# Stores issued by SyncE, one-hots of stage B by ScalarE, half a bias product, an earlier turn, and the deviation applied to the column table

## The chip, the cores and the metric

The kernel runs on one core of one Trainium2 chip. The metric is the device time of one execution in microseconds (us). A core has five engines that take their instructions from streams of their own and meet by semaphores: TensorE (PE, with its weight loads PEld), VectorE (DVE), ScalarE (ACT), GpSimd (POOL) and SyncE (SP). ACT, SP and POOL can issue DMAs. A change of under about 0.3%, 14 us, can't be told from none.

## The reference, cut to what matters

x holds 100,000 nodes with 64 features; 50,000 edges go from src to dst, sorted by dst, each with a type (0 to 7) and a weight. Four message-passing layers follow, each with a layer norm, a ReLU and a residual sum.

```python
h = jnp.maximum(_layernorm(x), 0.0)
x = x + sage(sage(h))                 # neigh = segment_sum(h[src], dst) * deg_inv; relu(h @ W_self + neigh @ W_neigh + b), twice
h = jnp.maximum(_layernorm(x), 0.0)
x = x + segment_sum(h[dst], src)      # the edges the other way round
h = jnp.maximum(_layernorm(x), 0.0)
x = x + relu(sum_r segment_sum(where(type == r, h[src] @ weight[r], 0), dst) + h @ self_loop_w.T)
h = jnp.maximum(_layernorm(x), 0.0)
x = x + segment_sum(h[dst] * edge_weight[:, None], src)
```

## The kernel before

The nodes are cut into 196 blocks of 512 rows (128 partitions, C = 4 columns, 64 features: a tile of 128x256, 128 KB). The program has a part ahead (weights, then `place_edges`, which sorts the edges by block in two orders, and does the first layer's norm and dense product), and five stages, each a call of `phase`, with a barrier between them.

- A: gathers rows of Y0 (the first layer's neighbour product) for the edges, sums them by block, divides by the degree, adds S0, applies ReLU and multiplies by the second layer's weights with the bias: stores Y1 and S1, two tiles a slot.
- B: gathers Y1, sums, adds S1, ReLU, adds x: stores X1.
- C: gathers X1 and norms the gathered rows (`edge_norm`), sums, adds X1: stores X2 and the normed H4.
- D: gathers H4, multiplies by the weights of the edge's type (`relational`), sums, adds H4's own product, ReLU, adds X2: stores X3.
- E: as C with the edge weight and without the norm behind: stores out.

Gathers: 49 groups (NG) of G = 8 chunks of 128 rows, 392 indirect DMAs a stage from POOL into `far`, 64 of its 65 columns.

Sums: work goes by slots, of which `iters` x 4 = 208 run in A, B, D and E and 204 in C. A slot is one block with up to two chunks of edges. For each, `place` (128x3x128, one-hots by row) is made by VectorE (L861) or, for the stages in `BY_ACT`, by ScalarE (`placing`, L758 three `Abs` into `apart` and L763 one `Relu`), and `spread` (L870) is the gathered rows times `hot`, the one-hots of the four columns. TensorE multiplies them (`front`, L699) and VectorE adds the carry of a block with several slots (`add_up`, L934). In E `hot` also holds the edge weight.

Order: every engine runs its own list of steps, `steps(eng, [(stage, ahead), ...])`, written out by hand. In iteration n of its loop an engine does each stage of its list, in that order, for slot n + ahead; four slots are one turn of the hardware loop, and U = 4 is the number of buffers of each tile. An engine that waits in a step has all its later steps waiting behind. `pair` steps run once for two chunks, `group` steps once for 8 chunks (four slots).

- SP: fetches the tile of S, H or x for a slot (`fetch_block`, L654; 5 slots ahead in A and B for S, 8 for H in D; x 4 ahead in B, 5 in D, 8 in C and E). In D alone it also stores (`store`, L628 reads the block's number from SBUF, L635 issues). At the end it waits for all landings (`land`).
- ACT: in A `activate` (L810), `evacuate` (L804) and the stores of Y1 and S1 (L632, one block number for both); in B only the store; in C `root`, `squares`, `placing`, `edge_squares`, `edge_root`, the store of X2 (2 ahead), and `store_normed` (L645: in every second slot two stores of H4, which wait for `normed`); in E `placing`, the two edge steps and the store.
- DVE: in C and E the rows of a group are normed in `edge_sum` (L880), `edge_centre` (L885), `edge_variance` (L890), `edge_invert` (L896) and `edge_scale` (L901: ReLU and the factor 1/deviation on the 128x512 rows, in place). `spreading` waits for `edge_scaled`.
- PE: in A `product` (L719, the bias as a product of ones3 with a 3x512 bf16 row, then L721, two fp32 products, recorded as four), `turn` (L712) and `front`; in D `transpose` (13 ahead), `front` (5), `multiply` (12), `turn` (6); ScalarE copies the turned tile (`evacuate`, L804).
- POOL: the gathers (L672).

Of the kernel before, what the change touches and what calls it, by code (L numbers as in the profile page):

```python
# [6 lines left out]
C, K, U = 4, 3, 4  # L7
# [19 lines left out]
BY_ACT = ("C", "E",)  # L27
# [457 lines left out]
def phase(nc, io, keepers, tag, a, rows_of, h_of, x_of, weights, bias, x_to, h_to,  # L485
          degrees=False, weighted=False, relational=False, sage=False, norm=True, edge_norm=False, chained=False):

    with ExitStack() as ctx:
# [67 lines left out]
        if edge_norm:  # L556
            edge_total, edge_centred, edge_squared, edge_varied, edge_rooted, edge_inverse, edge_scaled = (
                sem(q(n)) for n in ("edge_total", "edge_centred", "edge_squared", "edge_varied", "edge_rooted", "edge_inverse", "edge_scaled"))
# [90 lines left out]
        def _(sp):  # L649
            def fetch_block(t, dst, arrived, used, first_only=False):  # L650
                def stage(n, u, r):
# [8 lines left out]
                       *([(store(sp), 0)] if relational else [])])  # L660
            if relational:
                land(sp, stored, n_out, 0)
# [19 lines left out]
        def _(pe):  # L682
# [32 lines left out]
            def product(n, u, r):  # L715
                until(pe, turn_out[u], r + 1)
                v, c = before(u, r, 2)
                until(pe, mixed[v], c)
                nc.tensor.matmul(ps_mix[u % 2][:, :], keepers["ones3"][:, :], keepers[bias][:, :], start=True, stop=False, skip_group_check=True)  # L719
                for j in range(2):  # L720
                    mm = nc.tensor.matmul(ps_mix[u % 2][:, j * 256:(j + 1) * 256], turned[:, u % 2, j, :],  # L721
                                          keepers[weights][:, :, :, :].rearrange("p c s d -> p (c s d)"), start=False, stop=(j == 1), skip_group_check=True)
                mm.then_inc(product_made[u], 1)
# [21 lines left out]
            if relational:  # L745
                steps(pe, [(transpose, 13, "pair"), (front, 5), (multiply, 12, "pair"), (turn, 6)])
            elif bias:
                steps(pe, [(product, 1), (turn, 2), (front, 5)])
            else:
                steps(pe, [(front, 5)])  # L750

        @block.scalar
        def _(act):
# [35 lines left out]
            def edge_squares(g):  # L789
                until(act, edge_centred, g + 1)  # L790
                act.sem_inc(taken, 1)
                until(act, edge_varied, g)
                nc.scalar.activation(edge_sq[:, :, :], far[:, bass.ds(g * G + 1, G), 0:D], ACT.Square).then_inc(edge_squared, 1)  # L793
# [20 lines left out]
            if relational:  # L814
                steps(act, [(kinds_evacuate, 13, "pair"), (evacuate, 6), (receive, 12, "pair"), *([(placing, 7)] if by_act else [])])
            elif norm:
                steps(act, [(root, 1), (squares, 2), (placing, 7), *of_edges, (store(act), 2), (store_normed(act), 0)])
            elif bias:
                steps(act, [(activate, 1), (evacuate, 2), *([(placing, 7)] if by_act else []), (store(act), 0)])
            elif sage:  # L820
                steps(act, [*([(placing, 7)] if by_act else []), (store(act), 0)])
            else:
                steps(act, [(placing, 7), *of_edges, (store(act), 2)])
            if chained:
                land(act, stored, 1, 2)
                if norm:
                    land(act, h_stored, 1, 0)
            elif not relational:
                land(act, stored, n_out, 0)

        @block.vector
        def _(dve):
# [65 lines left out]
            def edge_scale(g):  # L898
                until(dve, edge_inverse, g + 1)
                rows = far[:, bass.ds(g * G + 1, G), 0:D]  # L900
                v.scalar_tensor_tensor(out=rows, in0=rows, scalar=0.0, in1=edge_st[:, 0, 3, :].unsqueeze(2).to_broadcast([128, G, D]),  # L901
                                       op0=ALU.max, op1=ALU.mult).then_inc(edge_scaled, 1)
# [280 lines left out]
```

## Time and profile before

Three runs: 4757.09 us in the median (4745.98 to 4758.61). The profiled execution took 4764.02 us, its span from first to last instruction is 4762.2 us, and TensorE's granted clock was 0.874 of full speed in the mean.

| stage | from, to (us) | length | stores on | fetches a slot on SP |
|---|---|---|---|---|
| weights, edges, first layer | 0, 1142 | 1142 | ACT, POOL | |
| A | 1142, 1785 | 643 | ACT, two a slot | 1 |
| B | 1785, 2474 | 689 | ACT, one | 2 |
| C | 2474, 3316 | 842 | ACT, two | 1 |
| D | 3316, 4155 | 839 | SP, one | 2 |
| E | 4155, 4762 | 607 | ACT, one | 1 |

How to read it: busy time counts only the records of work; the issuing of DMAs, register work and waits are not in it. A row of "ACTq" or "SPq" in a timeline is such an issue, and its duration is that of the issue, not of the transfer. "idle before <-issue" means that the engine waited for nothing that the profile shows. A tile's view gives the first and last start of each group, and a stage's pace follows from these and the count.

### The profile page before, as it was taken

To read this page: it belongs to the slowest core of one execution; us is meant where nothing else is said; L and a number is where in the kernel's file an instruction comes from. 1 tells how busy PE (TensorE), PEld (TensorE's weight loads), DVE (VectorE), ACT (ScalarE), POOL (GpSimd) and SP (SyncE) were. 2 spreads that over 40 slices of the span, in tenths; PEclk is the share of its full clock that TensorE was granted. 3 is DMA by queue.
4 is the path that set the end of the run, shared out by engine and by line. 5 is a ranking of instruction groups with operands and counts; after the bars stand their busy time and mean duration, and the time that the engine had idled before them with its cause. 6 is when DMAs were issued, how large, how long until landed. Compare 5 with 4: busy or idle time off the path is not lost. (4 is left out here: it accounts for less than half of the span.)

```text
span 4762.2 us, 96046 instructions
## 1 busy us (share of the span) xinstructions
PE 3403.8 (71%) x16137; PEld 2469.3 (52%) x16137; DVE 3514.3 (74%) x9598; ACT 1459.8 (31%) x3623; POOL 3077.8 (65%) x2754
## 2 busy tenths in 40 slices
PE   4888888812999994555545656565899999657777
PEld 3444444411777773333334444443788888545556
DVE  6888888832999986877877888886677777556665
ACT  1222222200333220000005555554333333156666
POOL 2777777777777707888837777300888881077772
PEclk9777777755999997988888898988999999979999
DMA  1222222201555544555543444333344443334444
GB/s 41 90 94 85 91 93 85 85 11 44 159 159 159 160 136 116 147 142 143 145 122 105 125 126 124 111 103 100 99 126 124 126 125 109 101 92 123 121 121 116
DMA packets 536419, 533.48 MB, mean 112 GB/s; under 512 B 107794, under 2 KB 485906, under 8 KB 536340
## 3 DMA queue, kind: packets, MB, share of 16 engines
q1 hardware_dynamic: 255284, 252.16, 17.6%
q10 hardware_dynamic: 193248, 214.52, 12.8%
q0 software_dynamic: 87808, 66.01, 8.0%
q14 instruction: 61, 0.50, 0.0%
q8 instruction: 18, 0.29, 0.0%
HBM read 288.61 MB, written 243.70 MB: 112 GB/s over the span
## 5 line engine op out<-in xcount | busy, mean ns | idle before, releaser
L672 POOL DMA_INDIRECT far<-X,edges x784 | 836.2, 1067 | 509.2 <-POOLq L48 270.8
L672 POOL DMA_INDIRECT far<-Y,edges x784 | 919.5, 1173 | 357.3 <-issue 227.1
L672 POOL DMA_INDIRECT far<-H,edges x392 | 516.3, 1317 | 414.7 <-POOLq L48 295.4
L699 PE MATMUL B_ps_sum<-B_spread,B_place 128*128 128x256 f32 x1278 | 378.6, 440 | 312.2 <-issue 147.6
L152 POOL DMA_INDIRECT placed_dst<-load,row x392 | 401.7, 1025 | 189.6 <-issue 119.3
L699 PEld LDWEIGHTS B_ps_sum<-B_spread,B_place 128*128 128x128 f32 x1278 | 258.1, 216 | 432.6 <-issue 256.6
L152 POOL DMA_INDIRECT placed_src<-load,row x392 | 402.6, 1027 | 119.5 <-issue 119.5
L351 DVE SCALAR_TENSOR_TENSOR junk<-iota,blk,acc 128x208 f32<-128x208 f32 x784 | 333.5, 426 | 155.8 <-PE acc L213 133.7
L699 PE MATMUL A_ps_sum<-A_spread,A_place 128*128 128x260 f32 x1278 | 318.0, 385 | 155.3 <-DVE A_spread L870 154.2
L696 PE MATMUL C_ps_sum<-C_xb,ident 128*128 128x256 f32 x418 | 160.8, 470 | 356.2 <-DVE C_spread L870 229.7
L699 PE MATMUL C_ps_sum<-C_spread,C_place 128*128 128x256 f32 x1254 | 358.0, 429 | 0.0
L699 PE MATMUL E_ps_sum<-E_spread,E_place 128*128 128x256 f32 x1278 | 331.1, 398 | 0.0
L699 PEld LDWEIGHTS A_ps_sum<-A_spread,A_place 128*128 128x128 f32 x1278 | 227.9, 192 | 181.8 <-issue 154.4
L699 PE MATMUL D_ps_sum<-D_spread,D_place 128*128 128x256 f32 x1278 | 313.1, 381 | 0.0
L696 PEld LDWEIGHTS C_ps_sum<-C_xb,ident 128*128 128x128 f32 x418 | 71.9, 213 | 447.6 <-issue 446.9
L193 PE MATMUL rows<-w_sage,turned 128*128 128x256 f32 x784 | 302.0, 522 | 0.0
L211 PE MATMUL acc<-block_hot,not_before 128*128 128x208 bf16 x782 | 230.3, 310 | 94.7 <-DVE junk L351 85.7
L699 PEld LDWEIGHTS C_ps_sum<-C_spread,C_place 128*128 128x128 f32 x1254 | 271.3, 216 | 46.7
L696 PE MATMUL E_ps_sum<-E_xb,ident 128*128 128x256 f32 x426 | 148.3, 431 | 184.2 <-DVE E_spread L870 144.2
L699 PEld LDWEIGHTS E_ps_sum<-E_spread,E_place 128*128 128x128 f32 x1278 | 257.6, 202 | 39.7
L912 DVE TENSOR_TENSOR D_by_kind<-far,D_kind 128x512 f32 (+1 forms) x196 | 135.6, 692 | 187.2 <-PE D_ps_kind L732 168.0
L758 ACT ACTIVATE E_apart<-iota,base 128x128 f32<-128x128 f32 x645 | 211.8, 391 | 144.6 <-issue 143.7
(247 smaller groups left out, 7881.6 us busy)
## 6 DMA issues: line engine op xcount, KB each, us to landing
D_hb<-H SPq DMA_DIRECT2D x216, 128.0 KB
E_xb<-X SPq DMA_DIRECT2D x216, 128.0 KB
A_hb<-S SPq DMA_DIRECT2D x213, 128.0 KB
B_hb<-S SPq DMA_DIRECT2D x213, 128.0 KB
D_xb<-X SPq DMA_DIRECT2D x213, 128.0 KB
B_xb<-in_x SPq DMA_DIRECT2D x212, 128.0 KB
C_xb<-X SPq DMA_DIRECT2D x212, 128.0 KB
out_x<-E_agg ACTq DMA_DIRECT2D x210, 128.0 KB
```

Of the source, the lines that this page charges most:

```text
L152: nc.gpsimd.indirect_dma_start(out=io["tab"][a], out_offset=bass.IndirectOffsetOnAxis(ap=row[:, a, t:t + 1], axis=0), in_=load[a][:, t, :] ...
L193: mm = nc.tensor.matmul(out[:, k * 256:(k + 1) * 256], turned0[:, 2 * q + k, :], keepers["sage0"][:, :, :, :].rearrange("p c s d -> p (c s ...
L211: nc.tensor.matmul(acc[a][:, 0:NBP], not_before[:, :], hot[a][:, (c - 1) % G, :], start=False, stop=True, skip_group_check=True)
L351: v.scalar_tensor_tensor(out=junk[a][:, :], in0=iota[:, :], scalar=blk[a][:, bass.ds(t, 1)], in1=acc[a][:, 0:NBP], op0=ALU.is_equal, op1=A ...
L672: nc.gpsimd.indirect_dma_start(out=far[:, c + 1, 0:D], out_offset=None, in_=io[rows_of][0:NB * BLK, :], in_offset=bass.IndirectOffsetOnAxi ...
L696: nc.tensor.matmul(p[:, 0:W], ident[:, :], xb[:, u, :], start=True, stop=False)
L699: mm = nc.tensor.matmul(p[:, 0:sums], place[:, u, k, :], rows.rearrange("p c d -> p (c d)"), start=(k == 0 and not relational and not chai ...
L758: d = nc.scalar.activation(apart[:, u % 2, k, :], iota[:, 0:128], ACT.Abs, bias=base[:, bass.ds(n, 1), k:k + 1].rearrange("p a k -> p (a k)"))
L912: v.tensor_tensor(by_kind[:, u % 2, :, :].rearrange("p k (r d) -> p k r d", d=D), far[:, bass.ds(m * 2 + 1, 2), 0:D].unsqueeze(2).to_broad ...
```

## The change

- `store` and `store_normed` are taken out of ScalarE's lists and put at the end of SyncE's, in A, B, C and E, with the same leads (2 for X2 and out in C and E, 0 else), and `land` for them too.
- `BY_ACT` gets "B": ScalarE makes B's `place`.
- `product` in A: the two products by the weights come first, the bias product last and for half the columns only (those of S1; Y1's part of the bias row is zero).
- D: `turn` 7 slots ahead for 6, `evacuate` 7 for 6.
- `edge_squares` on ScalarE gets a second pass, a `Relu` of the group's rows in place; `edge_scale` on VectorE waits for it and multiplies `hot` (128x8x4 of a group) by 1/deviation where it multiplied the rows (128x8x64).

```diff
--- before.py
+++ after.py
@@ -24,7 +24,7 @@
 PC = 16
 NP = NB * BLK // (128 * PC)
 FREED = 1024
-BY_ACT = ("C", "E",)
+BY_ACT = ("B", "C", "E",)
 FAR = 1.0e6
 EPS = 1e-5
 ROUND = float(3 << 22)
...
@@ -657,9 +657,10 @@
             own_ahead, x_ahead = lead if relational else 5, 8 if chained else norm_lead + 3
             steps(sp, [*([(fetch_block(h_of, hb, own_in, turn_out if relational else whole, relational), own_ahead)] if own else []),
                        *([(fetch_block(x_of, xb, x_in, summed if chained else mixed, chained), x_ahead)] if x_of else []),
-                       *([(store(sp), 0)] if relational else [])])
-            if relational:
-                land(sp, stored, n_out, 0)
+                       (store(sp), 2 if chained else 0), *([(store_normed(sp), 0)] if norm else [])])
+            land(sp, stored, n_out if not norm else 1, 2 if chained else 0)
+            if norm:
+                land(sp, h_stored, 1, 0)
             if own:
                 land(sp, own_in, 1, own_ahead)
             if x_of:
@@ -716,10 +717,11 @@
                 until(pe, turn_out[u], r + 1)
                 v, c = before(u, r, 2)
                 until(pe, mixed[v], c)
-                nc.tensor.matmul(ps_mix[u % 2][:, :], keepers["ones3"][:, :], keepers[bias][:, :], start=True, stop=False, skip_group_check=True)
                 for j in range(2):
-                    mm = nc.tensor.matmul(ps_mix[u % 2][:, j * 256:(j + 1) * 256], turned[:, u % 2, j, :],
-                                          keepers[weights][:, :, :, :].rearrange("p c s d -> p (c s d)"), start=False, stop=(j == 1), skip_group_check=True)
+                    nc.tensor.matmul(ps_mix[u % 2][:, j * 256:(j + 1) * 256], turned[:, u % 2, j, :],
+                                     keepers[weights][:, :, :, :].rearrange("p c s d -> p (c s d)"), start=(j == 0), stop=False, skip_group_check=True)
+                mm = nc.tensor.matmul(ps_mix[u % 2][:, :].rearrange("p (c s d) -> p c s d", s=2, d=D)[:, :, 1, :], keepers["ones3"][:, :],
+                                      keepers[bias][:, :].rearrange("p (c s d) -> p c s d", s=2, d=D)[:, :, 1, :], start=False, stop=True, skip_group_check=True)
                 mm.then_inc(product_made[u], 1)
 
 
@@ -743,7 +745,7 @@
                 mm.then_inc(messages, 1)
 
             if relational:
-                steps(pe, [(transpose, 13, "pair"), (front, 5), (multiply, 12, "pair"), (turn, 6)])
+                steps(pe, [(transpose, 13, "pair"), (front, 5), (multiply, 12, "pair"), (turn, 7)])
             elif bias:
                 steps(pe, [(product, 1), (turn, 2), (front, 5)])
             else:
@@ -790,7 +792,11 @@
                 until(act, edge_centred, g + 1)
                 act.sem_inc(taken, 1)
                 until(act, edge_varied, g)
-                nc.scalar.activation(edge_sq[:, :, :], far[:, bass.ds(g * G + 1, G), 0:D], ACT.Square).then_inc(edge_squared, 1)
+                rows = far[:, bass.ds(g * G + 1, G), 0:D]
+                nc.scalar.activation(edge_sq[:, :, :], rows, ACT.Square).then_inc(edge_squared, 1)
+                until(act, edge_squared, g + 1)
+                act.sem_inc(taken, 1)
+                nc.scalar.activation(rows, rows, ACT.Relu).then_inc(edge_clipped, 1)
 
             def edge_root(g):
                 until(act, edge_varied, g + 1)
@@ -812,21 +818,13 @@
 
             of_edges = [(edge_squares, 14, "group"), (edge_root, 11, "group")] if edge_norm else []
             if relational:
-                steps(act, [(kinds_evacuate, 13, "pair"), (evacuate, 6), (receive, 12, "pair"), *([(placing, 7)] if by_act else [])])
+                steps(act, [(kinds_evacuate, 13, "pair"), (evacuate, 7), (receive, 12, "pair"), *([(placing, 7)] if by_act else [])])
             elif norm:
-                steps(act, [(root, 1), (squares, 2), (placing, 7), *of_edges, (store(act), 2), (store_normed(act), 0)])
+                steps(act, [(root, 1), (squares, 2), (placing, 7), *of_edges])
             elif bias:
-                steps(act, [(activate, 1), (evacuate, 2), *([(placing, 7)] if by_act else []), (store(act), 0)])
-            elif sage:
-                steps(act, [*([(placing, 7)] if by_act else []), (store(act), 0)])
-            else:
-                steps(act, [(placing, 7), *of_edges, (store(act), 2)])
-            if chained:
-                land(act, stored, 1, 2)
-                if norm:
-                    land(act, h_stored, 1, 0)
-            elif not relational:
-                land(act, stored, n_out, 0)
+                steps(act, [(activate, 1), (evacuate, 2), *([(placing, 7)] if by_act else [])])
+            elif by_act:
+                steps(act, [(placing, 7), *of_edges])
 
         @block.vector
         def _(dve):
@@ -897,9 +895,10 @@
 
             def edge_scale(g):
                 until(dve, edge_inverse, g + 1)
-                rows = far[:, bass.ds(g * G + 1, G), 0:D]
-                v.scalar_tensor_tensor(out=rows, in0=rows, scalar=0.0, in1=edge_st[:, 0, 3, :].unsqueeze(2).to_broadcast([128, G, D]),
-                                       op0=ALU.max, op1=ALU.mult).then_inc(edge_scaled, 1)
+                dve.sem_inc(taken, 1)
+                until(dve, edge_clipped, g + 1)
+                picks = hot[:, bass.ds(g * G + 1, G), :]
+                v.tensor_tensor(picks, picks, edge_st[:, 0, 3, :].unsqueeze(2).to_broadcast([128, G, C]), ALU.mult).then_inc(edge_scaled, 1)
                 if isinstance(g, int) and g == NG - 1:
                     dve.wait_ge(edge_scaled, NG)
                     dve.sem_inc(edge_scaled, FREED)
```

The part left out (L557) adds a semaphore `edge_clipped`.

## Rows read from the trace of the kernel before

**Rows 1.** Timeline of stage D, engine SP: start us, us, engine, line, operation.

```profile
3600.12 0.34 SPq L654 DMA_DIRECT2D D_hb<-H  x1
...
3613.32 0.36 SPq L635 DMA_DIRECT2D X<-D_xn  x1
3615.11 0.34 SPq L654 DMA_DIRECT2D D_hb<-H  x1
```

**Rows 2.** Waits of SP's DMA queue, whole span: us in total, times, longest us.

```profile
SPq L654 <- PE C_ps_sum L699: 569.1, 206, 36.1
SPq L654 <- DVE A_whole_sum L959: 347.8, 195, 24.6
SPq L654 <- PE E_ps_sum L699: 325.8, 212, 36.7
...
SPq L654 <- DVE B_whole_sum L959: 173.3, 111, 21.8
...
SPq L654 <- DVE D_xn L970: 13.8, 50, 0.7
```

**Rows 3.** Views of five tiles, their stores: duration min/median/max, first and last start.

```profile
L632 ACTq DMA_DIRECT2D Y<-A_made x208: 338/343/356, 1180.5 to 1783.6; - x104
...
L635 ACTq DMA_DIRECT2D X<-B_xn x208: 338/338/344, 1820.0 to 2469.1; - x104
...
L635 ACTq DMA_DIRECT2D X<-C_agg x206: 338/338/372, 2526.9 to 3312.5; - x103
...
L635 SPq DMA_DIRECT2D X<-D_xn x208: 355/356/374, 3376.8 to 4152.1; - x104
...
L635 ACTq DMA_DIRECT2D out_x<-E_agg x210: 338/343/380, 4209.1 to 4758.9; - x105
```

**Rows 4.** Stages A to E: busy us (xinstructions) of PE, PEld, DVE, ACT, POOL; clock, DMA.

```profile
1142.00:1785.00 643.00, 617.63 (x2743) 440.67 (x2743) 579.89 (x1701) 182.62 (x419) 416.80 (x392) 0.98 0.51 148
1785.00:2474.00 689.00, 377.77 (x1276) 257.79 (x1277) 535.54 (x1271) 0.00 (x0) 502.49 (x392) 0.87 0.49 139
2474.00:3316.00 842.00, 482.06 (x1676) 343.59 (x1674) 642.03 (x1388) 427.67 (x1147) 427.69 (x392) 0.87 0.39 112
3316.00:4155.00 839.00, 737.07 (x4910) 656.38 (x4910) 600.92 (x1445) 264.88 (x802) 516.25 (x392) 0.98 0.41 115
4155.00:4762.00 607.00, 425.97 (x1704) 330.98 (x1704) 356.19 (x673) 359.21 (x958) 408.46 (x392) 0.91 0.41 113
```

**Rows 5.** Waits between engines, whole span.

```profile
DVE B_spread L870 <- POOLq L677: 120.7, 36, 19.7
```

**Rows 6.** Timeline of stage C, engine ACT; in brackets the idle time before.

```profile
2809.05 1.38 ACTq L645 DMA_DIRECT2D H<-C_hn  x2
2810.87 0.30 ACT L774 ACTIVATE C_st<-C_st,eps 128x8 f32<-128x8 f32 x1 [3.13 <-issue]
```

**Rows 7.** Timeline of stage A, engine PE.

```profile
1300.33 0.38 PE L719 MATMUL A_ps_mix<-b,ones 3*128 3x512 bf16 x1
1300.64 1.13 PE L721 MATMUL A_ps_mix<-w_sage,A_turned 128*128 128x256 f32 x4
```

**Rows 8.** The chain that ended last, in order of time: start us, us, what.

```profile
4707.82 0.34 ACTq L635
...
4709.91 0.34 ACTq L635
```

**Rows 9.** Timeline of stage A, engine ACT.

```profile
1299.98 0.34 ACTq L632 DMA_DIRECT2D Y<-A_made  x1
1300.41 0.39 ACTq L632 DMA_DIRECT2D S<-A_made  x1
```

**Rows 10.** Groups of instructions by line: busy us, mean ns of one.

```profile
L758 ACT ACTIVATE E_apart<-iota,base 128x128 f32<-128x128 f32 x645 | 211.8, 391 | 144.6 <-issue 143.7 <-DVE E_agg L934 1.0
...
L861 DVE TENSOR_TENSOR B_place<-base,B_behind 128x384 f32<-128x384 f32 x213 | 118.7, 557 | 1.1 <-issue 1.1
...
L901 DVE SCALAR_TENSOR_TENSOR far<-far,C_edge_st 128x512 f32 (+1 forms) x49 | 33.6, 686 | 0.0
```

More of the change, by code:

```diff
@@ L556, in phase @@
         if edge_norm:
-            edge_total, edge_centred, edge_squared, edge_varied, edge_rooted, edge_inverse, edge_scaled = (
-                sem(q(n)) for n in ("edge_total", "edge_centred", "edge_squared", "edge_varied", "edge_rooted", "edge_inverse", "edge_scaled"))
+            edge_total, edge_centred, edge_squared, edge_clipped, edge_varied, edge_rooted, edge_inverse, edge_scaled = (
+                sem(q(n)) for n in ("edge_total", "edge_centred", "edge_squared", "edge_clipped", "edge_varied", "edge_rooted", "edge_inverse", "edge_scaled"))
         if degrees:
```

## The prediction

> **What bounds the kernel now.** I read the busy time by stage first, then the waits of SyncE's own DMA queue, then single turns of the engines' timelines. An engine here does two things: its records of work, and the loading of a block number, the wait and the issue of each DMA, which the page doesn't count as busy. So a stage can be bound by an engine that looks idle, and the timeline has to be read for the distance from one DMA issue to the next.
>
> Stage D shows this. SP issues three DMAs a slot there (fetch H, fetch X, store X3). One turn of its loop is four slots, 12 DMAs, and takes 14.99 us; the first eleven distances sum to 13.20 us, 1.20 us from one issue to the next, and the last, over the turn, is 1.79 [rows 1]. Over the stage SP waited only 13.8 us for D_xn, in 50 waits of 0.28 us (about one a turn, so a distance without it is (13.20 - 0.28) / 11 = 1.17 us), against 347.8 us in A, 173.3 in B, 569.1 in C and 325.8 in E, where it issues one or two DMAs a slot [rows 2]. D's 208 stores go from 3376.8 to 4152.1 [rows 3], 775.3 us over 207 intervals, 3.745 a slot. Without the 13.8 us of waiting, SP's own work is (775.3 - 13.8) / 207 = **3.68 us for a slot with three DMAs**, 1.23 us for each, and it makes SP (nearly) D's bound. B gives a second price: 208 slots with leads of 5 and 4 are 213 + 212 fetches, and (689 - 173.3) / 425 = 1.21 us with the stage's start and end in it; without some 10 us for these 1.19.
>
> Slots of the other stages, by their stores [rows 3]: A 603.1 / 207 = 2.913 us, B 649.1 / 207 = 3.136, C 785.6 / 205 = 3.832, E 549.8 / 209 = 2.631.
> - **B** is bound by the gathers. POOL is busy 502.5 of 689 us [rows 4], each of the 392 gathers takes 1.28 us, with some 0.3 us of issue between, and VectorE's spread waits 120.7 us for them [rows 5].
> - **C** looks 71% busy on VectorE and 51% on ScalarE [rows 4], but ScalarE's instruction stream is full: the two stores of H take 1.38 us of it and nothing of ScalarE's work can start for 3.13 us ahead of its next square root, where the row names "issue" and no other engine [rows 6]. ScalarE also issues X2's store in each slot. It sets the 3.83.
> - **A** is bound by TensorE, 617.6 of 643 us busy [rows 4]. The bias product takes 0.31 us of a slot from its start to that of the weights' product [rows 7].
> - **E** has its gathers for most of its time (POOL 408.5 of 607 us busy [rows 4]) and in the drain behind them the chain that ended last is ScalarE's, a slot every 2.09 us [rows 8].
>
> **The change part by part.**
> (1) *Stores by SyncE in A, B, C, E.* ScalarE loses one to two DMA issues a slot, SP gets them, behind its fetches in the same stream. All of its DMAs count.
> B: SP gets three DMAs a slot, the same mix as D: two fetches and one store. The 173.3 us of SP's waiting in B are the cover, and 208 stores x 1.2 = 250 us are more than it. By D's price the slot becomes 3.68 us, by B's own 3 x 1.19 = 3.57, both above the gathers' 3.136: +113 and +90 us over 207 slots. I take 3.62, **+100**. Bounds: +85 for a store a little cheaper than a fetch, +124 with D's whole 3.745.
> C: SP gets fetch, X2 and H, by D's price 3.68 against 3.832: 205 x -0.15 = **-31**. Bounds: 0 if the wait for `normed`, behind which the next fetch and store are queued on SP, costs as much; -54 at 3.57. The fetch runs 8 slots ahead and PE needs it at 5, so some 3 slots (11 us) cover it.
> A: SP gets one fetch and two stores, but these share one block number: ScalarE now starts S1's 0.43 us behind Y1's [rows 9]. Eight full DMAs, four of 0.43 and 0.6 more for the turn of the loop are 8 x 1.17 + 1.72 + 0.6 = 11.7 us in four slots, 2.92 a slot; with B's cheaper DMA 8 x 1.19 + 1.72 = 11.2, 2.81. Against 2.913 that is -21 to +2, and two bounds that lie so close add up a little where they alternate. I take **-5**, bounds -20 and +8: SP takes over as the bound near the old pace.
> E: two DMAs a slot, (8 x 1.17 + 0.6) / 4 = 2.49 us, below the present 2.631 while gathers set it, above the drain's 2.09. From 4707.82 [rows 8] to the end at 4762.2 are 26 such slots: 26 x 0.40 = +10.
> (2) *B's one-hots by ScalarE.* VectorE loses 213 x 557 ns = 119 us; ScalarE, with no work in B [rows 4], gets 3 x 0.39 + 0.56 = 1.7 us a slot (its three distances at E's 391 ns, and one pass over 128x384 that I put at VectorE's 557 at most) [rows 10]: it lies under 3.68. VectorE is not what binds B, so the direct gain is nothing. There is an indirect one. The gathers are slower in B than in E (502.5 / 392 = 1.28 against 408.5 / 392 = 1.04 us [rows 4]); a difference between the two is that VectorE makes the one-hots in B. B may get its gathers up to 0.24 us faster, 95 us in all. Once SP holds B at 3.6 a slot, that too is hidden: 0.
> The Trainium skill says so too ("SBUF — State Buffer", Who interferes with whom): a VectorE instruction with two SBUF inputs contends with a GpSimd instruction that reads SBUF. By that rule B's gathers speed up; it makes the change faster only if they still bound B.
> (3) *Half the bias product, last in A.* 256 columns less of a 512-column bf16 product, whose whole step is 0.31 us [rows 7]: at most 0.16 and probably 0.1 us a slot, 20 us if TensorE stayed the bound. SP at 2.81 to 2.92 a slot holds it: nothing beyond the -5 above.
> (4) *D's turn one slot sooner, 7 for 6.* It gives TensorE's turn and ScalarE's copy of it another slot of time, but SP stays at 3.68. D can win at most SP's 13.8 us of waiting; I take half, **-7** (bounds -14 and 0). The turn now needs a block that SP fetched one slot ago, not two; the fetch lands before, since SP issues it first in its slot.
> (5) *Deviation on the column table.* In C and E 49 passes of 686 ns over 128x512 become passes over 128x32, a sixteenth of the elements; VectorE saves at most 49 x 0.69 = 34 us in each stage [rows 10], and ScalarE gets 49 Relu passes over 128x512, some 49 x 0.7 us, in time that the stores left. VectorE binds neither stage: 0 in C. In E fewer of VectorE's long passes with two SBUF inputs lie beside the gathers: 49 of them, 0 to 0.2 us each, I take **-5**.
> E in all: +10 - 5 = **+5** (bounds -5 and +15).
>
> Sum: A -5, B +100, C -31, D -7, E +5 = **+62 us**. On the profiled execution, 4764.0 us, that is 4826; the median of the runs, 4757.1, lies 7 us lower, so I predict 4819.
>
> **Rivals.**
> (a) *Faster: SP is not the limit.* D is paced by TensorE (737 of 839 us busy [rows 4]) and the 1.17 us between SP's issues are partly waiting that the records don't show; a store then costs SP perhaps half, and up to some 0.9 us a DMA (2.7 a slot) SP stays under all the others. Then B runs at the gathers' faster pace (-95, drain -8), C without ScalarE's 3 us block (VectorE's 642 busy us of 842 are its floor, half way is -100), A -20, D -14, E -5: -242, 4515 on the median. The decisive point is the price of a DMA on SP: below 1.04 us (3.136 / 3) B no longer loses. For it: TensorE's busy share. Against it: B's price comes out like D's although B's SP has time to spare, and ScalarE, another engine, needs (1.38 - 0.34) = 1.04 us from one store of H to the next in a full stream [rows 6]; at that price B stands at 3.12 to 3.27, the draw below. Chance 0.10.
> The Trainium skill stands on both sides ("DMA: Bandwidth & Descriptors", Issuing engines are not separate DMA queues): several issuers save only the sequencer's time, "usually small relative to the DMA itself". Here the row decides: the issue is the large part. Taken as small, that sentence gives this rival's time.
> (b) *A draw.* A store costs SP only that 1.04 us, in B with two cheap fetches 3.3 a slot (+34), and C follows to 3.6 (-48), with A -5, D -7, E +5: -21 to 0, some 4745. Chance 0.08.
> (c) *Slower still.* A tips over as well, because SP's waits in it (`whole`, then `mixed`) come one behind the other, 0.15 us a slot (+31); C's `normed` wait eats its gain (0); B at 3.745 (+124), E +15: +170, 4927 on the median; with one of them alone 4850 to 4880. For it: four queues of work now in one stream, each waiting in line. Against it: a lead of 3 slots on every fetch. Chance 0.12.
> (d) That the stores don't move isn't possible by the diff; that the half product or the sooner turn do nothing is already in the sum.
>
> **How the numbers follow.** Forecast 0.70, (a) 0.10, (b) 0.08, (c) 0.12. The bounds of the forecast are A -20 to +8, B +85 to +124, C -54 to 0, D -14 to 0, E -5 to +15. They sum to -8 and +147, but don't all fall on one side: 4775 to 4885, with part of (c) and the upper edge of (b) in it. A measurement can tell about 0.3%, 14 us. Faster is (a) and half of (b): 0.14; same 0.06; slower 0.80.
>
> **What would show it.** Right: SP's waits in B fall from 173 us to under 30; B's stores stand 3.55 to 3.75 us apart and B lasts some 790 us; C's stores 3.6 to 3.75 apart and ScalarE's wait named "issue" gone; A's stores 2.8 to 2.95 apart with TensorE under 95% busy; gathers in B end long before the stage. Wrong: SP still waits 100 us or more in B, or B's slots lie under 3.3 us (rival a), or C's slots above 3.8 (rival c).

## The result and the profile after

The changed kernel takes 4838.2 us in the median (4832.2 to 4845.0), the kernel before 4757.9 in the same measurements: ratio 1.0174, 95% interval 1.0153 to 1.0196, 80 us slower. The forecast was 4819, slower, with 4775 to 4885 as its range. The profiled execution took 4838.2 us, its span is 4836.5 us, 74.3 us more than before.

The waits of SP's DMA queue, whole span: us in total, times, longest us. They answer to [rows 2].

```profile
SPq L654 <- PE E_ps_sum L700: 64.5, 31, 36.3
SPq L654 <- PE C_ps_sum L700: 47.3, 5, 35.7
SPq L654 <- ACT D_turned L810: 34.0, 4, 27.7
SPq L654 <- DVE A_whole_sum L958: 26.2, 2, 24.6
SPq L654 <- DVE B_whole_sum L958: 22.5, 2, 22.0
...
SPq L654 <- DVE D_xn L969: 5.1, 2, 4.0
```

In A, B and C the number of waits has fallen from 195, 111 and 206 to 2, 2 and 5. What is left is nearly the one long wait at each stage's start (24.6, 22.0, 35.7 us). SP's stream is full in A, B, C and D; only in E does it still wait now and then (31 times). B's wait of 173.3 us has become 22.5.

The stores of the five stages, the views of their tiles (duration min/median/max, first and last start), as in [rows 3]:

```profile
L632 SPq DMA_DIRECT2D Y<-A_made x208: 332/333/374, 1174.7 to 1809.1; - x104
...
L635 SPq DMA_DIRECT2D X<-B_xn x208: 355/356/359, 1849.0 to 2600.2; - x104
...
L635 SPq DMA_DIRECT2D X<-C_agg x206: 332/332/359, 2658.0 to 3402.7; - x103
...
L635 SPq DMA_DIRECT2D X<-D_xn x208: 355/356/363, 3466.6 to 4229.3; - x104
...
L635 SPq DMA_DIRECT2D out_x<-E_agg x210: 355/356/356, 4288.5 to 4832.2; - x105
```

From the first to the last store: A 634.4 us (before 603.1), B 751.2 (649.1), C 744.7 (785.6), D 762.7 (775.3), E 543.7 (549.8). The differences are +31.3, +102.1, -40.9, -12.6 and -6.1: their sum, +73.8, is nearly the whole difference of the spans (74.3). For one slot (one interval between stores) that is A 3.065 us, B 3.629, C 3.633, D 3.685, E 2.601.

Busy time in A, B and D, columns as in [rows 4]:

```profile
1142.00:1812.00 670.00, 610.19 (x2743) 444.93 (x2743) 578.02 (x1696) 182.61 (x419) 412.74 (x391) 0.98 0.48 142
1812.00:2604.00 792.00, 404.80 (x1278) 270.38 (x1278) 448.74 (x1057) 302.60 (x860) 387.23 (x392) 0.84 0.43 121
...
3406.00:4232.00 826.00, 736.89 (x4912) 656.67 (x4912) 601.15 (x1445) 265.10 (x803) 457.28 (x392) 0.97 0.41 117
```

VectorE has 87 us less in B (535.5 to 448.7) and ScalarE took 302.6 of work there, and B is 103 us longer: neither is what B waits for. TensorE in A is at 610 of 670 us, no longer full. Of the changes meant to speed things up, one shows at once: B's 392 gathers take 387.2 us of POOL for 502.5. They are not what B waits for either. The gathers of A and B, first and last start:

```profile
L673 POOL DMA_INDIRECT far<-Y,edges x784: 940/947/2562, 1139.3 to 2319.7; - x196
```

The last gather of B starts at 2319.7, 280 us ahead of B's last store; before, it started at 2408.6, 60 us ahead.

Waits between engines in the changed kernel: us in total, times, longest us.

```profile
ACT C_st L776 <- DVE C_st L996: 250.3, 102, 3.9
...
DVE B_xn L969 <- DMA B_xb<-in_x: 125.6, 81, 2.1
...
PEld D_ps_turn L713 <- DMA D_hb<-H: 66.6, 107, 2.3
...
DVE B_xn L969 <- DMA X<-B_xn: 59.4, 56, 2.3
```

The first line shows ScalarE's stream set free in C: its square root now waits for VectorE, where it stood behind stores named "issue" [rows 6]. The DMA waits are new: VectorE in B waits 125.6 us for x and 59.4 us for a store to land, and TensorE in D 66.6 us for H. Taken alone they read like slow transfers. They are late issues: B's wait for x falls to 1.9 us when only B's store leaves SP (e3), and D's for H is gone when D's store leaves it (e10).

One turn of SP in B and one in A, starts and durations (us):

```profile
2304.16 0.33 SPq L654 DMA_DIRECT2D B_hb<-S  x1
2305.25 0.33 SPq L654 DMA_DIRECT2D B_xb<-in_x  x1
2306.41 0.36 SPq L635 DMA_DIRECT2D X<-B_xn  x1
2307.69 0.33 SPq L654 DMA_DIRECT2D B_hb<-S  x1
```

```profile
1300.21 0.33 SPq L632 DMA_DIRECT2D Y<-A_made  x1
1300.65 0.38 SPq L632 DMA_DIRECT2D S<-A_made  x1
1301.88 0.35 SPq L654 DMA_DIRECT2D A_hb<-S  x1
1303.07 0.33 SPq L632 DMA_DIRECT2D Y<-A_made  x1
...
1306.66 0.38 SPq L632 DMA_DIRECT2D S<-A_made  x1
1308.44 0.36 SPq L654 DMA_DIRECT2D A_hb<-S  x1
...
1312.51 0.33 SPq L632 DMA_DIRECT2D Y<-A_made  x1
```

In B, 1.09, 1.16 and 1.28 us from issue to issue. In A, S1's store comes 0.44 us behind Y1's, the fetch 1.23 behind that, the next store 1.19 behind the fetch, and 1.78 over the loop's turn; from 1300.21 to 1312.51 are 12.30 us for four slots, 3.07 each.

### The profile page after: what moved, and what is told of

It reads as the page before. It is cut to its first block and busy times, and to the rows that moved or that the text cites. A ratio compares the mean times of both kernels' runs of the same rounds, so it can differ in the third digit from the quotient of the medians.

```text
span 4836.5 us, 98012 instructions
## 1 busy us (share of the span) xinstructions
PE 3443.1 (71%) x16139; PEld 2503.0 (52%) x16139; DVE 3373.8 (70%) x9384; ACT 1801.0 (37%) x4581; POOL 2862.5 (59%) x2754
## 5 line engine op out<-in xcount | busy, mean ns | idle before, releaser
L673 POOL DMA_INDIRECT far<-X,edges x784 | 799.2, 1019 | 771.7 <-POOLq L48 533.4
L673 POOL DMA_INDIRECT far<-Y,edges x784 | 802.3, 1023 | 388.3 <-issue 228.6
L673 POOL DMA_INDIRECT far<-H,edges x392 | 457.3, 1167 | 398.0 <-POOLq L48 278.8
L700 PE MATMUL B_ps_sum<-B_spread,B_place 128*128 128x256 f32 x1278 | 404.8, 463 | 386.6 <-issue 286.8
L700 PEld LDWEIGHTS B_ps_sum<-B_spread,B_place 128*128 128x128 f32 x1278 | 270.4, 226 | 520.7 <-issue 484.3
L700 PE MATMUL C_ps_sum<-C_spread,C_place 128*128 128x256 f32 x1254 | 374.1, 444 | 0.0
L700 PEld LDWEIGHTS C_ps_sum<-C_spread,C_place 128*128 128x128 f32 x1254 | 285.4, 228 | 52.5
L816 ACT ACTIVATE A_made<-A_ps_mix 128x512 f32<-128x512 f32 x209 | 124.8, 597 | 450.9 <-PE A_ps_mix L723 411.2
L969 DVE SCALAR_TENSOR_TENSOR B_xn<-B_whole_sum,B_xb 128x256 f32<-128x256 f32 x209 | 88.7, 425 | 290.8 <-DMA B_xb<-in_x 125.6
L765 ACT ACTIVATE B_place<-B_apart 128x384 f32<-128x384 f32 x215 | 112.4, 523 | 471.4 <-PE B_ps_sum L700 471.3
```

The source lines that it names most:

```text
L673: nc.gpsimd.indirect_dma_start(out=far[:, c + 1, 0:D], out_offset=None, in_=io[rows_of][0:NB * BLK, :], in_offset=bass.IndirectOffsetOnAxi ...
L700: mm = nc.tensor.matmul(p[:, 0:sums], place[:, u, k, :], rows.rearrange("p c d -> p (c d)"), start=(k == 0 and not relational and not chai ...
L765: nc.scalar.activation(place[:, u, :, :], apart[:, u % 2, :, :], ACT.Relu, bias=1.0, scale=-1.0).then_inc(placed[u], 1)
L816: nc.scalar.activation(made[:, u, :, :].rearrange("p s (c d) -> p c s d", d=D), ps_mix[u % 2][:, :].rearrange("p (c s d) -> p c s d", s=2, ...
L969: v.scalar_tensor_tensor(out=xn[:, u, :], in0=rest, scalar=0.0, in1=xb[:, u, :], op0=ALU.max, op1=ALU.add).then_inc(mixed[u], 1)
```

## The experiments

Theory S: SP's instruction stream (block number, wait, issue) is the price, 3.6 us for three DMAs. Theory Q: with stores and fetches in one queue the transfers land late, and that is the price. Theory P, from part (2) of the change: B's gathers are held up by VectorE's one-hots. All medians and ratios are against the kernel before, run beside them on the same chip.

| run | what it is | median us | ratio | interval |
|---|---|---|---|---|
| e1 | before, stores on SP | 4855.5 | 1.0201 | 1.0182 to 1.0220 |
| e2 | changed, stores on ScalarE | 4707.4 | 0.9893 | 0.9875 to 0.9912 |
| e3 | changed, B's store on ScalarE | 4656.5 | 0.9779 | 0.9759 to 0.9800 |
| e4 | changed, A's and B's on ScalarE | 4617.7 | 0.9701 | 0.9683 to 0.9719 |
| e5 | changed, one block number for B's two fetches | 4722.5 | 0.9924 | 0.9908 to 0.9941 |
| e6 | e4 with A's old bias product | 4607.5 | 0.9686 | 0.9670 to 0.9702 |
| e7 | e4, bias product last, all columns | 4623.0 | 0.9718 | 0.9700 to 0.9736 |
| e8 | before, B's one-hots on ScalarE | 4662.8 | 0.9806 | 0.9789 to 0.9824 |
| e9 | e6 with the old scaling in C and E | 4613.8 | 0.9698 | 0.9680 to 0.9715 |
| e10 | e6, stores of D (X3) and of H4 on ScalarE | 4438.8 | 0.9326 | 0.9309 to 0.9344 |
| e11 | e10 with C's stores swapped (X2 on ScalarE, H4 on SP) | 4443.2 | 0.9336 | 0.9319 to 0.9353 |
| e12 | e10 with D's old turn | 4506.9 | 0.9465 | 0.9449 to 0.9481 |

### The stores alone, and all but the stores (e1, e2)

```diff
 # e1, on the kernel before: SP's list gets (store(sp), ...) and (store_normed(sp), 0), ScalarE's lose theirs
-                       *([(store(sp), 0)] if relational else [])])
+                       (store(sp), 2 if chained else 0), *([(store_normed(sp), 0)] if norm else [])])
```

> The kernel before with only the stores of A, B, C and E moved to SyncE; one-hots, bias product, turn and deviation stay as they were. Theory S (SP's instruction stream is the price: 3.6 us a slot with three DMAs, 3.05 with A's fetch and pair of stores): A +30, B +100, C -40, D 0 (SP waits 14 us as before), E about 0: total about +90 us, 4848. Theory Q (stores and fetches in one DMA queue land later, the transfers are the price): the same total. If the one-hots on ScalarE or the deviation had cost the time instead, this kernel would be at or below 4757.

```diff
 # e2, on the changed kernel: ScalarE's lists get the stores of A, B, C, E back
+            mine = [(store(act), 2 if chained else 0), *([(store_normed(act), 0)] if norm else [])]
-                steps(act, [(root, 1), (squares, 2), (placing, 7), *of_edges])
+                steps(act, [(root, 1), (squares, 2), (placing, 7), *of_edges, *mine])
...
```

> The changed kernel with all stores of A, B, C and E issued by ScalarE as before: everything of the change but its store part. Theory S: A falls by the bias half, 0.1 us a slot, to 2.8 (-20 us); B goes at its gathers' pace, and these are faster without VectorE's one-hots: -80 to -150; C is bound by ScalarE's stream, which gets the 49 Relu passes too: 0 to +30; D -10; E -5 to +30: total 4580 to 4680. Rival (the one-hots on ScalarE are as slow as on VectorE because ScalarE then carries store and one-hots, 2.9 us a slot): B no better than -40, total above 4700.

The stores alone make the kernel 97 us slower, the rest alone makes it 51 us faster, and both together 80 slower, not 46: part of what the rest brings is lost behind the stores. The stores of e1, tile views of A, B and D, and then SP's wait in D:

```profile
L632 SPq DMA_DIRECT2D Y<-A_made x208: 332/332/375, 1172.6 to 1808.5; - x104
...
L635 SPq DMA_DIRECT2D X<-B_xn x208: 355/356/359, 1848.8 to 2599.4; - x104
...
L635 SPq DMA_DIRECT2D X<-D_xn x208: 355/356/364, 3469.8 to 4245.5; - x104
```

```profile
SPq L654 <- DVE D_xn L963: 13.6, 49, 0.7
```

A (1808.5 - 1172.6) / 207 = 3.07 us a slot and B 3.63, the changed kernel's paces without any other part of the change. D stays at 3.747 with SP's 13.6 us of waiting in it. That e1 can't tell Theory S from Theory Q was said ahead: both give this total.

The stores of e2, tile views of B and C:

```profile
L637 ACTq DMA_DIRECT2D X<-B_xn x208: 338/343/383, 1836.6 to 2392.0; - x104
...
L637 ACTq DMA_DIRECT2D X<-C_agg x206: 338/338/372, 2447.9 to 3273.8; - x103
```

B's slot falls to 2.68 us. C's rises from 3.83 to 4.03, 40 us over the stage: ScalarE's stream, full already, got 49 Relu passes of 0.63 us (31 us) and their waits too. So this part has a price where ScalarE's stream is the bound; in the changed kernel the stores' move hides it. A doesn't go to 2.8 but to 2.99, slower than before, which neither theory had: e6 and e7 are about that. With A and C slower than expected the total, 4707, lies above the 4580 to 4680 that were expected, though B gained its 94 us.

### B's store given back (e3), and A's too (e4)

```diff
+ACT_STORES = ("B",)          # e4: ("A", "B")
-                       (store(sp), 2 if chained else 0), ...
+                       *([(store(sp), 2 if chained else 0)] if tag not in ACT_STORES else []), ...
+            mine = [(store(act), 0)] if tag in ACT_STORES else []    # at the end of ScalarE's list
```

> The changed kernel with B's store alone given back to ScalarE. Theory S: B leaves 3.63 us a slot for its gathers' pace, 2.6 to 2.7 us: 590 to 620 us long against 792, all other stages unchanged: about 4650. If SP is not B's limit (rival: TensorE's or VectorE's chain): B stays within 30 us.

> The changed kernel with the stores of A and B given back to ScalarE; C and E keep theirs on SP. Theory S: as with B's alone, and A falls from 3.065 us a slot to TensorE's pace with the half bias product, 2.8: another -50 us: about 4600. If the half product is worth nothing, A stops at the old 2.91 and the total is 20 us higher.

The stores of B in e3, tile view:

```profile
L637 ACTq DMA_DIRECT2D X<-B_xn x208: 343/348/378, 1847.4 to 2405.2; - x104
```

557.8 / 207 = 2.69 us a slot; the move of one store out of SP's list is worth 182 us of the changed kernel's time. That one store makes B slower by 102 us where the one-hots would have made it faster by 93 (e8). It fits Theory S and Theory Q alike, since the store leaves SP's stream and SP's queue at once. e4 brought 39 us more, not 50, since A stops at 2.985.

### The price itself (e5)

```diff
+            def fetch_both(n, u, r):
+                b = sp.value_load(ids[0:1, 0, bass.ds(n, 1)], min_val=0, max_val=NB + U)
+                until(sp, whole[u], r)
+                sp.dma_start(hb[:, u, :], ...)
+                until(sp, mixed[u], r)
+                sp.dma_start(xb[:, u, :], ...)
+            steps(sp, [(fetch_both, 5), (store(sp), 0)])        # in B
```

> The changed kernel; in B SP reads the block's number once for both fetches of a slot (x then 5 slots ahead like S). The DMAs, their bytes and their queue are the same. Theory S (SP's instructions are the price): each of B's slots loses 0.6 to 0.7 us of SP's stream, 3.63 becomes about 3.0, B -125 us, total about 4715. Theory Q (stores and fetches in one queue land late, the transfers are the price): B stays at 3.6, total within 15 us of 4838.

SP's timeline in B and the tile view of its stores:

```profile
2156.76 0.33 SPq L660 DMA_DIRECT2D B_hb<-S  x1
2157.19 0.38 SPq L662 DMA_DIRECT2D B_xb<-in_x  x1
2158.42 0.36 SPq L635 DMA_DIRECT2D X<-B_xn  x1
2159.61 0.33 SPq L660 DMA_DIRECT2D B_hb<-S  x1
```

```profile
L635 SPq DMA_DIRECT2D X<-B_xn x208: 355/356/363, 1854.1 to 2477.2; - x104
```

The same DMAs with the same bytes in the same queue (x is fetched 5 slots ahead for 4), and B's slot falls from 3.63 to 3.01 us, 128 us over the stage. The second fetch now starts 0.43 us behind the first instead of 1.09: this 0.66 us a slot is what B gained (0.62). Theory Q is out for B, and so is a bound by the transfers. More than half of a DMA's 1.1 to 1.2 us on SP is the work on its block's number, which two DMAs can share. The load itself is less than half of that; the changed kernel's trace has it for the stores of A to E (the view of L628):

```profile
L628 SPq TENSOR_LOAD <-ids x1040: 262/267/282, 1172.6 to 4831.5; - x174
```

The load takes 0.27 us; the rest of the 0.66 are register instructions and the gaps between them. The whole kernel gained only 116 us: C and D, whose code is as in the changed kernel, took 7 and 6 us more in this trace (751.6 and 768.3 us of stores). In a single stage, differences of that size between two traces mean nothing by themselves.

### A's bias product (e6, e7)

```diff
 # e6: on e4, the product of the kernel before
+                nc.tensor.matmul(ps_mix[u % 2][:, :], keepers["ones3"][:, :], keepers[bias][:, :], start=True, stop=False, skip_group_check=True)
...
 # e7: on e4, last as in the change, but all 512 columns
-                mm = nc.tensor.matmul(ps_mix[u % 2][:, :].rearrange(...)[:, :, 1, :], ...
+                mm = nc.tensor.matmul(ps_mix[u % 2][:, :], keepers["ones3"][:, :], keepers[bias][:, :], start=False, stop=True, skip_group_check=True)
```

> As e4 (stores of A and B on ScalarE, A 2.985 us a slot), with A's bias product as before: 512 columns, ahead of the products by the weights. If the new order or the half product made A slower than its old 2.914, A goes back to 2.91: -15 us, 4602. If A's 2.985 has another cause (ScalarE's list, the gathers), A goes up by the 0.1 us that the half product saves: 3.09, 4640.

> As e4, with the bias product last but over all 512 columns. If the place in the order costs (the product stands ahead of the turn instead of behind the sums), A is at 3.05 to 3.1 us a slot, e4's 2.985 plus the 0.1 us of 256 columns: +22 us, 4640. If the narrow product costs (its weights' turn is too short to hide the next weight load), A falls to 2.91: 4602.

The stores of A in e4, e6 and e7, in this order (tile views):

```profile
L634 ACTq DMA_DIRECT2D Y<-A_made x208: 343/348/387, 1177.0 to 1794.8; - x104
```

```profile
L634 ACTq DMA_DIRECT2D Y<-A_made x208: 343/348/356, 1177.3 to 1780.4; - x104
```

```profile
L634 ACTq DMA_DIRECT2D Y<-A_made x208: 338/348/388, 1178.3 to 1797.3; - x104
```

e4 2.985, e6 2.914, e7 2.990 us a slot. The old product gives A's old pace, to the third digit, and 512 columns at the end cost no more than 256. So the half product saves nothing of A's time, and its place at the end costs 0.07 us a slot, 15 us in A where TensorE sets A's pace. Both expectations of e7 missed: it isn't slower by the width, nor is the width the cost. Busy time of e4, a wait of its TensorE in the same 400 us, and busy time of e6:

```profile
1200.00:1600.00 400.00, 387.66 (x1742) 281.81 (x1741) 370.88 (x1072) 115.96 (x268) 308.35 (x301) 1.00 0.54 156
```

```profile
PE A_ps_sum L703 <- issue: 12.3, 34, 0.4
```

```profile
1200.00:1600.00 400.00, 400.00 (x1786) 285.33 (x1785) 375.05 (x1099) 120.05 (x276) 310.98 (x293) 1.00 0.54 159
```

In e6 TensorE is busy for all of the 400 us, in e4 for 387.7. The missing 12.3 us are 34 idle times of 0.36 us ahead of the sums, one in each turn of four slots; the profile shows no other engine that TensorE waited for there. The work of a slot did shrink, from 2.914 to 387.66 us in 134 slots, 2.89: the idle time takes back more than the half product saves. Why the idle time comes with the product last stays open. In the changed kernel the order costs nothing: e1, with the old product, has A at 3.07 too, since SP sets it.

### The gathers and the one-hots (e8)

```diff
-BY_ACT = ("C", "E",)
+BY_ACT = ("B", "C", "E",)
```

> The kernel before with B's one-hots made by ScalarE, nothing else. Theory of the port: B's gathers, 1.587 us from one to the next, fall to about 1.35 as in e2, B -95 us, 4660. Rival (the gathers are fixed in pace and only the tail gains): B -10 us, 4748.

The tile view of B's stores in e8, and then the gathers in B's window (length, POOL busy, count, clock, DMA share, GB/s):

```profile
L635 ACTq DMA_DIRECT2D X<-B_xn x208: 338/343/383, 1818.5 to 2374.3; - x104
```

```profile
1786.00:2380.00 594.00, 409.75 (x393) 0.90 0.58 162
```

One line of the change makes the kernel 93 us faster by itself. B's gathers take 1.04 us for 1.28 [rows 4], and B goes at 2.69 us a slot for 3.136. By the Trainium skill ("SBUF — State Buffer", Who interferes with whom) a VectorE instruction with two SBUF inputs contends with a GpSimd instruction that reads SBUF. B agrees: its gathers get faster when VectorE's 213 one-hots go. It isn't a fixed price for each such instruction, though. The gathers of e1 in B and in D:

```profile
1814.00:2606.00 792.00, 411.94 (x393) 0.84 0.41 121
...
3413.00:4252.00 839.00, 417.27 (x393) 0.98 0.39 115
```

In B the one-hots are still on VectorE and the slot is stretched to 3.63 us by SP, and the gathers take 411.9 / 393 = 1.05 us, nearly as little as in e8. More room between VectorE's passes would explain that, but two rows speak against it as the whole cause. D has the same code, the same pace and the same length of 839 us in the kernel before and in e1, and its gathers take 1.32 us there [rows 4] and 1.06 here. And A has VectorE busier than B (579.9 of 643 us against 535.5 of 689), makes its one-hots on it too, and its gathers take 1.06 us [rows 4]. So e8 shows that the one-hots cost B 93 us in the kernel before; what decides how much a gather loses to VectorE's passes, their density or how the two happen to fall on each other, is open.

### The scaling (e9)

```diff
 # on e6, edge_scale as before, edge_squares without the Relu pass
+                v.scalar_tensor_tensor(out=rows, in0=rows, scalar=0.0, in1=edge_st[:, 0, 3, :]..., op0=ALU.max, op1=ALU.mult)
-                v.tensor_tensor(picks, picks, edge_st[:, 0, 3, :]..., ALU.mult)
```

> As e6 (stores of A and B on ScalarE, those of C and E on SP, A's bias product as before) with the deviation multiplied into the gathered rows by VectorE as before, without ScalarE's Relu pass. C stays at SP's 3.63 us a slot, so 0 there; E runs by its gathers, which lie beside 49 longer VectorE passes: +2 to +8 us. Total 4608 to 4616. Rival: the passes lie on C's path: C +25 us or more, total 4635.

6 us slower than e6, with intervals that overlap. The traces agree in size: C the same to 0.01 us a slot, E 2.615 for 2.590 (546.5 against 541.2 us from first to last store), and its gathers, in e9,

```profile
4007.00:4530.00 523.00, 394.90 (x392) 0.93 0.40 116
```

take 394.9 us of POOL against e6's 389.9. So this part is worth about 5 us, in E, and nothing in C while SP binds it. The other traces bear this out: with the new scaling E's stores last 539.5 to 543.8 us in all ten kernels that have it, with the old one 545.8 (e1), 546.5 (e9), 549.2 (e8) and 549.8 (before).

### Two DMAs a slot for each engine (e10, e11), and D's turn (e12)

```diff
-ACT_STORES = ("A", "B")
-ACT_NORMED = ()
+ACT_STORES = ("A", "B", "D")     # e11: ("A", "B", "C", "D"), and ACT_NORMED = ()
+ACT_NORMED = ("C",)
```

> As e6, with D's store and C's two stores of the normed rows also issued by ScalarE, so that SP has at most two DMAs a slot anywhere and ScalarE at most two. Theory S: D leaves SP's 3.68 for TensorE's pace, 3.45 to 3.6 (-15 to -45 us); C leaves 3.63 for the work of VectorE (82% busy) or of ScalarE's stream, which gets one of the two kinds of stores back: 3.1 to 3.3 (-70 to -100 us). Total about 4490. Rival: C and D are at a second bound already (D's TensorE is 96% busy): total above 4570.

> As e10, with the split of C the other way: X2's store by ScalarE, the two stores of H by SP, which wait for `normed` there with the next fetch behind. Theory S: the same number of DMAs on each engine, so C within 15 us of e10's. If the wait for `normed` is what costs ScalarE's stream in C, this one is faster than e10 by 20 us or more.

e10, the tile views of its stores in C (X2's, on SP) and D (on ScalarE), and busy time in mid D:

```profile
L637 SPq DMA_DIRECT2D X<-C_agg x206: 355/356/840, 2434.7 to 3081.6; - x103
...
L637 ACTq DMA_DIRECT2D X<-D_xn x208: 337/338/376, 3148.5 to 3836.1; - x104
```

```profile
3400.00:3700.00 300.00, 295.39 (x2087) 273.70 (x2087) 249.84 (x609) 120.58 (x347) 218.54 (x181) 1.00 0.46 134
```

C falls to 3.156 us a slot (-96 us against e6's 743.2 us of stores), D to 3.322 (-73 against 760.1), where TensorE is busy 295.4 of 300 us: a bound of work at last, not of issue. D gained more than the 15 to 45 us expected. In C, SP waits for other engines again (162.3 us in 82 waits) and isn't full any more. The whole kernel is 6.7% faster than the one before and beats both. e11 has C at 3.185, 6 us more, and the same total within its interval: in C it's the number of DMAs on an engine that counts, not which of them wait for `normed`.

```diff
 # e12, on e10
-                steps(pe, [(transpose, 13, "pair"), (front, 5), (multiply, 12, "pair"), (turn, 7)])
+                steps(pe, [(transpose, 13, "pair"), (front, 5), (multiply, 12, "pair"), (turn, 6)])
-                steps(act, [(kinds_evacuate, 13, "pair"), (evacuate, 7), ...
+                steps(act, [(kinds_evacuate, 13, "pair"), (evacuate, 6), ...
```

> As e10, where TensorE binds D (295 of 300 us busy in mid stage, 3.322 us a slot), with D's turn and its copy 6 slots ahead as before the change. In the kernel before, TensorE waited 52.6 us for D_turned in 204 waits. If the sooner turn took that wait off the path, D loses 0.25 us a slot without it: +50 us, 4490. Rival: the sooner turn was worth only SP's 13 us that the changed kernel showed: 4439 to 4455.

The tile view of D's stores in e12, and TensorE's wait:

```profile
L637 ACTq DMA_DIRECT2D X<-D_xn x208: 337/338/366, 3151.6 to 3906.7; - x104
```

```profile
PE D_ps_sum L696 <- ACT D_turned L812: 57.6, 211, 0.7
```

3.648 us a slot against e10's 3.322, 68 us: TensorE waits 57.6 us again for the turned tile, and the loads of its weights with it. The sooner turn is worth 68 us when TensorE binds D (some 50 were expected), and 13 us in the changed kernel, where SP holds D at 3.68 (e1 with the old turn has 3.747, the changed kernel 3.685).

## Why the prediction was right, and where it missed

- **What bounds.** ScalarE's stream in C is shown by e1, e2 and e10, the gathers and the one-hots beside them in B by e8, TensorE in A by e6 (400 of 400 us). The price of three DMAs on SP, which rival (a) doubted, is shown by the same 3.63 to 3.69 us a slot in three stages with different work, and for B by e5. D itself was a weaker witness than the prediction took it for: with SP relieved and the old turn TensorE holds D at 3.648 (e12), so in the kernel before two bounds, 3.65 and 3.68, stood side by side and made 3.745. Rival (a) was half right: TensorE is as slow as SP in D, but SP's price is no lower for it.
- **The signs** that were put down: SP's waits in B (22.5 us), B's slot and length, C's slot and its ScalarE wait, TensorE in A (91% busy) and the early end of B's gathers came as said. A's stores did not: 3.065 us apart, not 2.8 to 2.95.
- **B, +100.** Measured +102.1, at 3.629 us a slot against the 3.62 taken. It lay between D's price and B's own, as put, with 1.09 us from S's fetch to x's and 1.16 to 1.28 elsewhere, the loop's turn left out.
- **C, -31.** Measured -40.9, within the bounds -54 and 0. SP's price there is 3.633, B's rather than D's 3.68. The wait for `normed` cost nothing that can be told (e11).
- **A, -5.** Measured +31.3, outside its bounds -20 and +8. This is the term that was mis-sized. That SP takes over as A's bound was right; its slot was put at 2.92 us or less and is 3.065. The sum had 8 x 1.17 + 0.6 = 9.96 us for the eight full distances of a turn of four slots, the loop's turn among them; in the turn of 12.30 us shown above they sum to 10.55, with 1.23 and more behind each second store and single distances of 1.3 to 1.4. The four short ones are as taken (1.75 for 1.72). Rival (c) has A at +31 too, but by waits, and SP has next to none there (26.2 us, 24.6 of it at the start). Part (3)'s saving, "probably 0.1 us a slot", is wrong on its own too: the width gives nothing and the place costs 0.07 us (e6, e7).
- **D, -7.** Measured -12.6, nearly all of the 14 us that the bound allowed; e1, which has the old turn and D's old pace, shows that it is the sooner turn's. With the old turn and D's store on SP the stores of D last 775.3 to 775.7 us in three traces, with the sooner one 760.1 to 770.5 in eight. "The fetch lands before" was wrong: H comes late, and TensorE's weight loads wait 66.6 us for it in 107 waits, without moving the pace, since SP sets it. That the turn would be worth 68 us without SP in the way (e12) was not seen.
- **E, +5.** Measured -6.1. The drain's +10 was about right: from the last gather's start to the last store are 86 us (4746.0 to 4832.2) for 74. The gathers' gain was under-sized: from the first to the last of E they take 510.9 us (4235.1 to 4746.0) for 526.7 (4158.1 to 4684.8), 16 us less for the 5 taken. e9 gives the scaling only 5 us, and e1, with the old scaling, has E at 2.611 against 2.631, so a part comes with the stores' move. By which way wasn't tried.
- **B's one-hots, 0 here and 95 us if the gathers still bound.** Both halves hold: 93 us by themselves (e8), hidden once SP holds B (3.626 us a slot in e1 without them, 3.629 with them). The reading behind it, that B's gathers are slower than E's since VectorE makes the one-hots, passes over A, whose one-hots VectorE makes too and whose gathers take 1.06 us [rows 4].
- The sum, +62, was 12 us short of the trace's +74: A's 36 us too low, C's, D's and E's 27 us too high together, B's 2 too low. So in part it is luck that the total came so close. The other 7 of the 19 us between 4819 and 4838 are the step from the profiled execution to the median, which lay 7 us below it before and at it after.

## What to carry to other kernels

A move of DMAs to an "idle" engine needs a count of its whole stream: so many DMAs a slot times the distance from issue to issue in a full stretch, not the 0.34 us of the record and not the busy share. Here three DMAs a slot are 3.6 us, two would be some 2.4 (an estimate, two thirds of it), and the best kernel is the one where no engine has three in a stage. The Trainium skill calls the sequencer's time to initiate a DMA "usually small relative to the DMA itself" ("DMA: Bandwidth & Descriptors", Issuing engines are not separate DMA queues). That is not so here, where the number's work is part of the price: SP's stream is held for 1.1 to 1.3 us for a DMA, and the stores of H, the only ones of the five stages for which the profile gives it, land 1.7 us after their issue (median):

```profile
H<-C_hn SPq DMA_DIRECT2D x204, 128.0 KB, 1.7
```

For B, e5 shows that the stream and not the transfers set the pace; C and D, at the same pace, got faster when a DMA left SP (e10). A gain beside a new bound is not lost but hidden, so a change that loses as a whole should be taken apart before it is thrown away: this one has parts worth 93 us (e8) and 68 us (e12, beside e10) in it.

## What the runs showed that wasn't expected

- Two DMAs that share one block number hold SP's stream for 1.66 us (e5, from 2156.76 to 2158.42), where two with a number each hold it for 2.25 (from 2304.16 to 2306.41 in the changed kernel).
- The time of a gather is not fixed by the code around it: in D, with the same code, pace and length, 392 gathers take 516.3 us of POOL in the kernel before [rows 4] and 417.3 in e1, with nothing gained, since SP and TensorE bind D.
- A 3x256 bias product took A's slot no lower than a 3x512 one, and its place in the order cost 15 us in a stage whose TensorE was full (e4, e6, e7).
